# Attention block: the last batch's sixteen projection tiles laid out by step

**Profile.** The page is one execution under the profiler, slowest core; times in us unless marked ns, Lnnn a source line. Parts: engine busy times, 40 slices in busy tenths (PEclk is TensorE's granted clock), DMA queues, the critical chain, the costliest instruction groups (busy, mean ns, idle before and its releaser), DMA issues.

```text
span 3342.9 us, 74125 instructions
## 1 busy us (share of the span) xinstructions
PE 3291.6 (98%) x30896; PEld 1753.6 (52%) x30896; DVE 2635.3 (79%) x2291; ACT 2478.6 (74%) x2766; POOL 1657.8 (50%) x1136
## 2 busy tenths in 40 slices
PE   7899999999999999999999999999999999999998
PEld 2455555555555555555555555555555555555554
DVE  6878778787787878878787787877878778787775
ACT  3877777777777777777777777777777777777776
POOL 0544636345373554635546364463634646455452
PEclk9999999999999999999999999999999999999999
DMA  3123232241332322323233222223223232242231
GB/s 123 39 55 86 68 89 64 52 111 46 86 76 44 108 62 73 86 50 91 62 75 82 74 71 61 80 74 89 58 58 96 61 86 67 49 111 53 57 83 42
DMA packets 250319, 242.09 MB, mean 72 GB/s; under 512 B 159360, under 2 KB 159360, under 8 KB 249984
## 3 DMA queue, kind: packets, MB, share of 16 engines
q1 hardware_dynamic: 249984, 237.36, 27.7%
HBM read 69.22 MB, written 33.55 MB: 31 GB/s over the span
## 4 chain that ended last, share of the span: by engine, by line
PE 96%; DVE 1%; ACT 1%; issue 1%; POOL 0%; DMA 0%; SPq 0%; ACTq 0%; DVEq 0%; POOLq 0%
PE sc L957 13%; PE sc L958 13%; PE proj L864 13%; PE proj L866 13%; PE proj L865 13%; PE o_acc L978 10%; PE side L936 8%; PE o_acc L984 7%; PE o_acc L972 3%; PE o_acc L974 2%; ACT p L527 1%; PE sc L864 1%; PE sc L866 1%; PE sc L865 1%; DVE max_all L671 0%
## 5 line engine op out<-in xcount | busy, mean ns | idle before, releaser
L527 ACT ACTIVATE p<-sc 128x1024 f32<-128x1024 f32 x1024 | 1048.5, 1024 | 764.2 <-PE sc L958 756.6
L390 POOL TENSOR_TENSOR pl<-p,ph 128x1024 f16<-128x1024 f32 x252 | 539.0, 2139 | 1483.9 <-ACT ph L534 1354.9
L671 DVE TENSOR_REDUCE max_all<-side 128x2 f32<-128x2048 f32 x512 | 1169.3, 2284 | 39.9 <-PE side L936 39.8
L534 ACT ACTIVATE ph<-p 128x1024 f16<-128x1024 f32 x1024 | 1082.5, 1057 | 24.5
L688 DVE TENSOR_TENSOR pl<-p,ph 128x1024 f16<-128x1024 f32 x772 | 1035.1, 1341 | 19.2 <-ACT ph L534 19.2
L957 PE MATMUL sc<-q_cross,k_cross 128*128 128x512 f16 x2048 | 777.1, 379 | 17.2 <-ACT p L527 15.5
L958 PE MATMUL sc<-q_main,k_main 65*128 65x512 f16 x2048 | 779.2, 380 | 0.0
L978 PE MATMUL o_acc<-v,ph 128*128 128x129 f16 x6144 | 574.9, 219 | 0.0
L645 DVE SCALAR_TENSOR_TENSOR nat_l<-proj,bq,nat_h 128x512 f16<-128x512 f32 x248 | 186.3, 751 | 357.7 <-ACT nat_h L506 356.5
L984 PE MATMUL o_acc<-v,pl 128*128 128x65 f16 x8192 | 414.6, 193 | 1.1 <-DVE pl L688 0.8
L972 PE MATMUL o_acc<-v,ph 128*128 128x65 f16 x2048 | 400.7, 196 | 0.5 <-ACT ph L534 0.5
(11 more groups left out here) (134 smaller groups left out, 3863.3 us busy)
## 6 DMA issues: line engine op xcount, KB each, us to landing
x_sb<-x SPq DMA_DIRECT2D x64, 512.0 KB, 5.7
stage<-x SPq DMA_DIRECT2D x120, 256.0 KB, 5.4
y<-stage SPq DMA_DIRECT2D x120, 256.0 KB, 2.0
q_cross<-nat_h SPq DMA_DIRECT2D x128, 128.0 KB, 2.3
q_cross<-nat_l SPq DMA_DIRECT2D x128, 128.0 KB, 2.3
k_cross<-nat_l SPq DMA_DIRECT2D x128, 128.0 KB, 2.4
k_cross<-nat_h SPq DMA_DIRECT2D x128, 128.0 KB, 2.3
q_main<-nat_h SPq DMA_DIRECT2D x128, 128.0 KB, 2.4
```

The lines of the kernel that those rows point to most:

```text
L527: nc.scalar.activation(p32[:, s % 2, :, :], sc[:, :, :], ACT.Exp, scale=1.0 / MS).then_inc(exp_done, 1)
L534: nc.scalar.activation(ph[:, s % RING, :, :], p32[:, s % 2, :, :], ACT.Copy).then_inc(ph_done, 1)
L671: nc.vector.tensor_reduce(max_all[:, :, n], side[:, :, :, :].rearrange("p h k t -> p h (k t)"), axis=AX.X, op=ALU.max).then_inc(max_reduce ...
```

**Timings so far.**

| what | before |
|---|---|
| time, median of 3 runs | 3344.9 us (3344.78 to 3346.91) |
| the profiled execution's own time | 3344.66 us |
| its span | 3342.9 us |
| TensorE (PE) busy | 3291.6 us (98%) |
| VectorE (DVE) busy | 2635.3 us (79%) |
| ScalarE (ACT) busy | 2478.6 us (74%) |
| GpSimd (POOL) busy | 1657.8 us (50%) |
| chain that ended last | PE 96% |
| granted clock of TensorE, mean | 0.999 |

**Task.**

```python
xn = group_norm(xf, gamma, beta)
qkv = jnp.einsum('oc,bct->bot', w_qkv, xn) + b_qkv[None, :, None]
h = qkv_attention(qkv, NUM_HEADS)
# inside: w = softmax(einsum('bct,bcs->bts', q*scale, k*scale)); out = einsum('bts,bcs->bct', w, v)
h = jnp.einsum('oc,bct->bot', w_proj, h) + b_proj[None, :, None]
return (xn + h).reshape(b, c, *spatial)
```

**Patch.** The last batch's sixteen tiles are laid out by a table from the step to a tile and its quarters of the contraction (four channel blocks of three matmuls each). Pairs 60 and 61 get ten halves each: both steps of rounds 0 and 1, then only the odd steps. Pair 62 gets halves in six odd steps, pair 63 a quarter in each of its first twelve steps. The q and k tiles of pairs 62 and 63 stay in pairs 60 and 61; the eight output tiles of batch 14 are spread as one, one, three and three. Since those tiles still read `ah` and `al` then, the turned rows of batch 15 go into the half of `v` that is no longer read. Loads, stores and residuals of batch 14's second half follow tile by tile, and the wait for a reloaded tile moves into `residual`, for all batches.

```diff
+        def turned(last):
+            if not last:
+                return ah, al
+            flat = v[:, 0, :, :, :].rearrange("p k h w -> p (k h w)")
+            return tuple(flat[:, i * PAIRS * T:(i + 1) * PAIRS * T].rearrange("p (c t) -> p c t", t=T) for i in range(2))
...
-        def tile_kind(p, r, first, last):
+        LO, HI = (0, 1), (2, 3)
+        LAST_SLOTS = (
+            {0: (0, LO), 1: (0, HI), 2: (1, LO), 3: (1, HI), 5: (2, LO), 7: (2, HI), 9: (3, LO), 11: (3, HI),
+             13: (4, LO), 15: (4, HI)},
+            {0: (0, LO), 1: (0, HI), 2: (1, LO), 3: (1, HI), 5: (2, LO), 7: (2, HI), 9: (3, LO), 11: (3, HI),
+             13: (5, LO), 15: (5, HI)},
+            {5: (6, LO), 7: (6, HI), 9: (7, LO), 11: (7, HI), 13: (8, LO), 15: (8, HI)},
+            {i: (9 + i // 4, (i % 4,)) for i in range(12)},
+        )
+        def tile_piece(p, r, part, first, last):
+            if last:
+                n, cs = LAST_SLOTS[p].get(2 * r + part, (None, None))
+                if n is None:
+                    return None
+                return ("qk", n, cs) if n < 4 else ("out", n - 4, cs)
+            cs = (LO, HI)[part]
             if r < 4:
-                return None if last and p >= 2 else "qk"
+                return "qk", r, cs
             if p < 2:
-                return None if first else "out"
-            return None if last else "v"
+                return None if first else ("out", CT * p + r - 4, cs)
+            return "v", key_tile(p, r), cs
+
+        def tile_ended(p, r, first, last):
+            ended = [t for t in (tile_piece(p, r, part, first, last) for part in range(2)) if t and t[2][-1] == CT - 1]
+            return ended[-1][0:2] if ended else (None, None)
...
-            def residual(bo, a):
-                for j in range(CT):
+            def residual(bo, a, tiles=range(CT)):
+                for j in tiles:
+                    pool.wait_ge(x_again[j], 16 * (2 * bo + a + 1))
                     nc.gpsimd.tensor_scalar(stage[:, j, :], stage[:, j, :], res_scale[:, j:j + 1], res_shift[:, j:j + 1],
                                             ALU.mult, ALU.add).then_inc(resid_done, 1)
...
+                if last and p == 3:
+                    residual(b - 1, 1, (2, 3))
                 if norm:
                     normalise(2)
                     normalise(3)
-                if p < 2 and not first:
-                    for j in range(CT):
-                        pool.wait_ge(x_again[j], 16 * (2 * (b - 1) + p + 1))
                 low_numerators(g, POOL_STEPS[1])
-                if p < 2 and not first:
+                if p < (1 if last else 2) and not first:
                     residual(b - 1, p)
...
                 low_numerators(g, POOL_STEPS[3])
+                if last and p == 2:
+                    residual(b - 1, 1, (0, 1))
...
-                    out_project(a, j, 0, sc[:, j % 2, :])
-                    out_project(a, j, 1, sc[:, j % 2, :])
+                    out_project(a, j, LO + HI, turned(True), sc[:, j % 2, :])
```

More of the change, by code:

```diff
@@ L286, in stack_max, with turn_half @@
                                  max_row[h * KT:(h + 1) * KT, :]).then_inc(max_stacked, 16)
-            def turn_half(g, p, u):
+            def turn_half(g, p, u, last=False):
                 half = slice(u * HALF, (u + 1) * HALF)
@@ L291, in turn_half, with load_tile @@
                 sp.sem_inc(turn_begun, 1)
-                for dst, src in ((ah, att_qh), (al, att_ql)):
+                into_h, into_l = turned(last)
+                for dst, src in ((into_h, att_qh), (into_l, att_ql)):
                     sp.dma_start_transpose(dst[:, p, half].rearrange("c (n t) -> c n t", t=P),
                                            src[:, u, :, :, :].rearrange("t n h d -> t (n h d)")).then_inc(att_turned[u], 16)
+            def load_tile(bo, at, a, j):
+                sp.wait_ge(stage_free[j], 16 * (2 * bo + a + 1))
+                sp.dma_start(stage[:, j, :], x_v[at, :, j, a * HALF:(a + 1) * HALF]).then_inc(x_again[j], 16)
             def load_again(bo, at, a):
                 for j in range(CT):
-                    sp.wait_ge(stage_free[j], 16 * (2 * bo + a + 1))
-                    sp.dma_start(stage[:, j, :], x_v[at, :, j, a * HALF:(a + 1) * HALF]).then_inc(x_again[j], 16)
+                    load_tile(bo, at, a, j)
             def store(bo, at, a, j):
@@ L313, in phase @@
                         sp.dma_start(x_sb[:, c, :], x_v[ahead, :, c, :]).then_inc(x_loaded[c], 16)
-                if p in (1, 2) and not first:
+                if p in (1, 2) and not (first or last):
                     store(b - 1, at, p - 1, CT - 1)
+                if last and p == 3:
+                    store(b - 1, at, 1, 0)
                 if p == 1:
-                    if not first:
+                    if not (first or last):
                         sp.wait_ge(out_summed, OB * (b - 1) + CT)
                         sp.sem_inc(turn_begun, 1)
-                    turn_half(g - 1, 0, 0)
+                    turn_half(g - 1, 0, 0, last)
                 if p == 2:
-                    if not first:
+                    if not (first or last):
                         sp.wait_ge(out_summed, OB * b)
                         sp.sem_inc(turn_begun, 1)
-                    turn_half(g - 2, 0, 1)
-                    turn_half(g - 1, 1, 0)
+                    turn_half(g - 2, 0, 1, last)
+                    turn_half(g - 1, 1, 0, last)
                 if has_next:
                     stack_pair(g + 1, 1 - par)
-                if p < 2 and not first:
+                if p < (1 if last else 2) and not first:
                     load_again(b - 1, at, p)
+                if last and p in (1, 2):
+                    store(b - 1, at, 0, p - 1)
+                    load_tile(b - 1, at, 1, p - 1)
                 if not (start or p == 1):
-                    turn_half(g - 1, (p - 1) % PAIRS, 1)
+                    turn_half(g - 1, (p - 1) % PAIRS, 1, last and p > 0)
+                if last and p == 2:
+                    store(b - 1, at, 0, 2)
+                    load_tile(b - 1, at, 1, 2)
+                if last and p == 3:
+                    store(b - 1, at, 1, 1)
+                    store(b - 1, at, 1, 2)
                 if p >= 2:
-                    turn_half(g, p, 0)
-                if p < 2 and not first:
+                    turn_half(g, p, 0, last)
+                if p < 2 and not (first or last):
                     store(b - 1, at, p, 0)
@@ L339, in phase @@
                     stack_max(g + 1, 1 - par)
-                if p < 2 and not first:
+                if p < 2 and not (first or last):
                     store(b - 1, at, p, 2)
+                if last and p == 2:
+                    store(b - 1, at, 0, 3)
+                    load_tile(b - 1, at, 1, 3)
+                if last and p == 3:
+                    store(b - 1, at, 1, 3)
             stack_pair(0, 0, start=True)
@@ L351, in _ @@
                 phase(B - 1, B - 2, None, p, 1, False, True)
-            turn_half(B * PAIRS - 1, PAIRS - 1, 1)
+            turn_half(B * PAIRS - 1, PAIRS - 1, 1, True)
             for a in range(2):
@@ L513, in tile_high @@
             def tile_high(b, p, r, vpar, first, last):
-                kind = tile_kind(p, r, first, last)
+                kind, n = tile_ended(p, r, first, last)
                 if kind == "qk":
-                    qk_high(b * PAIRS + p + 2, (p + 2) % PAIRS, r)
+                    qk_high(b * PAIRS + p + 2, (p + 2) % PAIRS, n)
                 if kind == "v":
-                    v_high(b + 1, 1 - vpar, key_tile(p, r))
+                    v_high(b + 1, 1 - vpar, n)
             def numerators(g, s, first=False):
@@ L660, in tile_low @@
             def tile_low(b, p, r, vpar, first, last):
-                kind = tile_kind(p, r, first, last)
+                kind, n = tile_ended(p, r, first, last)
                 if kind == "qk":
-                    qk_lower(b * PAIRS + p + 2, (p + 2) % PAIRS, r)
+                    qk_lower(b * PAIRS + p + 2, (p + 2) % PAIRS, n)
                 if kind == "v":
-                    v_lower(b + 1, 1 - vpar, key_tile(p, r))
+                    v_lower(b + 1, 1 - vpar, n)
                 if kind == "out":
-                    add_output(b - 1, p, r - 4)
+                    add_output(b - 1, n // CT, n % CT)
             def max_reduce(g, n):
@@ L857, in gn_group_var, with three @@
                 mm(side[:, 0, 0, 0:CT], group_avg[:, :], chan_var[:, :], start=True, stop=True).then_inc(gvar_summed, 1)
-            def three(bank, weights, moving, part):
-                for c in (2 * part, 2 * part + 1):
+            def three(bank, weights, moving, cs):
+                for c in cs:
                     wh, wl = weights(c)
@@ L867, in three, with qk_project @@
                 return last
-            def qk_project(g, p, n, part, bank=proj):
+            def qk_project(g, p, n, cs, bank=proj):
```

(66 more changed lines are left out.)

**After the run.** The edit hardly moved the run time (-0.16%).

| | before | after |
|---|---|---|
| time, median of 22 runs each | 3346.48 us | 3341.2 us |
| range of the runs | 3344.34 to 3347.82 | 3339.41 to 3343.1 |
| span of the profiled execution | 3342.9 us | 3337.6 us |

The ratio is 0.9984, with a 95% interval of 0.9978 to 0.999: faster by 5.3 us, which is 0.16%. Forecast were 3335 us, from 3331 to 3339, so the time lies outside the range. (The 3344.9 us given for the kernel before is the median of the first three of its 22 runs.) The spans differ by 5.3 us too, so the two traces hold the whole gain.

What follows compares the result with a forecast made beforehand. Prediction: TensorE bounds pairs 60 and 61 but idles 14.0 us in pairs 62 and 63. Terms: -15.6 + 1.9 + 1.0 + 1.0 + 2.0 = -9.7 us, giving 3335.2 us; predicted 3335 us, from 3331 to 3339.

Steps and rivals of the forecast that it cites:

- the 0.2% that had been given a chance of 0.18: Whole kernel: the outcome that its time stays within 0.2% of the kernel before; chance 0.18.
- Pairs 60 and 61 give back their six half tiles each: Pairs 60 and 61: each loses 6 x 1.30 = 7.8 us of TensorE work, nearly all counting: -15.6 us.
- bunched VectorE work: First pairs of the last batch: VectorE's load stays while they shorten, put at 2 us.
- Pair 62 grows by 1.9 us and pair 63 by 1.0: Each gets 7.8 us; pair 62 exceeds its idle 5.9 by 1.9, pair 63 must fit quarters in steps, +1.0.
- The opposite case: Pairs 62 and 63: moved pieces lengthen a serial score-exponential loop by all 15.6 us, cancelling the gain; 3348 us.
- GpSimd's late subtraction costs 1 us: Pair 60: two rounds 1.3 us shorter each make GpSimd's next subtraction 1.8 us late, 1 us on the path.

**Why the prediction was too low.**

The forecast was 3335 us, 9.7 us less than before; the change gave 5.3, which is within the 0.2% that had been given a chance of 0.18. The forecast was right in direction and missed mainly in one term, by 4.5 us; the others were off by less than 1 us each.

**Pairs 60 and 61 give back their six half tiles each: 15.6 us, less 2 us for bunched VectorE work.** That holds, to within 0.7 us, where GpSimd is not in the way: pair 61 shrank by 6.45 us, and with GpSimd's additions moved out of the way pair 60 shrank by 6.43. Together 12.9 against the 13.6 forecast.

**Pair 62 grows by 1.9 us and pair 63 by 1.0.** Measured +1.90 and +0.36 (with the additions moved +2.35 and +0.37). Most of the moved half tiles did run in TensorE's idle time. In pair 63 its busy time rose from 28.80 us to 34.47, while the pair grew by 0.36 us; its window in the kernel before is:

```profile
3282.20:3319.00 36.80, 28.80 (x384) 19.22 (x382) 21.84 (x19) 34.13 (x36) 11.92 (x8) 1.00 0.07 16
```

The opposite case, in which all 15.6 us would lengthen these pairs, did not come about.

**GpSimd's late subtraction costs 1 us.** This is the step that failed: the mechanism was named, but its term was mis-sized. In pair 60, after its residual, GpSimd adds the bias to two tiles of the last input ahead of its next subtraction. Moving only these additions, in pairs 60 and 61, behind the pair's last subtraction took the changed kernel from 3341.2 us (ratio to the kernel before 0.9984) to 3335.57 us (ratio 0.9967, interval 0.9955 to 0.9979), with pair 60 falling from 50.26 to 44.73 us. That is the main cause of the missing gain: 5.5 us in the pair where 1 was forecast. The same move in the kernel before gave nothing (ratio 0.9999, interval 0.999 to 1.0008), because the subtraction had 0.83 us to spare there. The term was too small in three ways:

- The subtraction started 3.2 us late, not 1.8. Without the additions in front, the time from one subtraction's start to the next was 10.58 us, against 12.59 in the kernel before; that takes 2.0 us, and 0.83 was spare, so 1.2 us. The other 2.0 came from GpSimd's own work getting longer: the additions took 7.13 us instead of 5.68 and the subtraction before them 2.75 instead of 2.14. All three began while a subtraction of VectorE was running, which none of them did in the kernel before. The prediction had kept these durations.
- It then took 3.18 us itself, against 2.13 before and 2.53 with the additions moved, so it ended 34.55 us into the pair instead of 30.70. Most of that reached the path: TensorE waited 3.23 us. The prediction let almost half of the lateness vanish in slack that no row had shown.
- The wait had a sequel. Behind it TensorE's granted clock was 0.50 for 5.8 us. With the wait filled by fourteen matmuls of zero weights the clock stayed at 1.00 and pair 60 took 48.94 us, so the slow clock was worth a net 1.3 us. Of the 5.5 us, 3.4 are the later start of the product that needs the subtraction (34.60 us into the pair, from 31.24 with the additions moved). What is left beside these two, about 0.8, fits two waits for VectorE (0.49 and 0.25 us) that showed with the wait filled and not with the additions moved; that part is read from the trace and was not isolated by a run.

Without the GpSimd term the forecast's sum would have been -10.7 us; the four pairs with the additions moved gave -10.25. That the half tiles sit unevenly, only in steps without a visit of the maxima, was not where the missing gain went.

**What to carry to other kernels.**

When a stage is shortened by taking work off its bottleneck, list each engine's queue between two deadlines in that stage: work that ended 0.83 us ahead of its deadline had no room in a stage that became 6.4 us shorter. A short operation that others wait for should stand ahead of long work that nobody needs yet; here the same 5.7 us of additions were free a few steps later. A wait that is about to land on TensorE should be priced with the clock behind it, and then checked for how much of the slow stretch other engines would have cost anyway.

**What the runs showed of the hardware.**

**TensorE's clock.** A single wait of 3.23 us, behind long and nearly unbroken work, was followed by 5.8 us at 0.50; waits of up to 1.1 us, in the last pairs of the kernel before, left the clock at 1.00. The Trainium skill (TensorE: Matmul & The Clock Gate, section What's actually happening) says that the clock is gated down to 1.2 GHz when the array has been idle; this trace agrees, with a half tile at 2.54 us instead of 1.29. The time lost to it was less than the stretch suggests: filling the wait with matmuls gave back 1.3 us of the 2.9 that half the clock for 5.8 us would cost.

**GpSimd beside VectorE.** GpSimd's subtraction took 2.13 us in most places and 3.18 in pair 60 of the changed kernel. There a subtraction of VectorE ran at the same time, and one was running when each of the two additions began, as the timelines of both engines in the kernel after show (GpSimd's subtraction began at 3173.18):

```profile
3165.78 1.38 DVE L742 TENSOR_TENSOR pl<-p,ph 128x1024 f16<-128x1024 f32 x1
3166.08 3.81 POOL L529 TENSOR_SCALAR x_sb<-x_sb,bproj 128x1024 f32<-128x1024 f32 x1
3169.29 1.21 DVE L742 TENSOR_TENSOR pl<-p,ph 128x1024 f16<-128x1024 f32 x1
3169.89 3.32 POOL L529 TENSOR_SCALAR x_sb<-x_sb,bproj 128x1024 f32<-128x1024 f32 x1
3173.20 1.18 DVE L742 TENSOR_TENSOR pl<-p,ph 128x1024 f16<-128x1024 f32 x1
```

The subtraction's extra 1.05 us is close to the 1.18 of the last of these instructions. The additions, 2.84 us each in the kernel before, took 0.97 and 0.48 us more, and VectorE's subtraction had 1.08 and 0.61 us left when they began. In the kernel before none was running then; VectorE's began 1.03 and 1.52 us into the additions, at 3168.13 and 3171.47 us, took their usual 1.22 us and left the additions at 2.84. Elsewhere VectorE paid: the same subtraction took 1.79 us instead of 1.22 in pair 62 of the kernel before, while GpSimd was at work. The Trainium skill (SBUF — State Buffer, section Who interferes with whom) says that a VectorE instruction with two SBUF inputs contends with a GpSimd instruction that reads SBUF. The traces agree, for the additions as for the subtractions; this is read from the times at which they began, and no run tried it by itself.
